# A tower of pair interactions: half of the slots turned, their sums taken by TensorE with 32-column weights of ones

**Profile.** The page is one execution under the profiler, slowest core; times in us unless marked ns, Lnnn a source line. Parts: engine busy times, 40 slices in busy tenths (PEclk is TensorE's granted clock), DMA queues, the critical chain, the costliest instruction groups (busy, mean ns, idle before and its releaser), DMA issues.

```text
span 949.6 us, 17660 instructions
## 1 busy us (share of the span) xinstructions
PE 832.5 (88%) x4484; PEld 502.5 (53%) x4484; DVE 789.3 (83%) x1024; ACT 817.1 (86%) x6304; POOL 488.1 (51%) x526
## 2 busy tenths in 40 slices
PE   2447989999898999989899898999989899998998
PEld 1213636556464654646465563646546365555657
DVE  0349899888989898988998889888989889997793
ACT  0359999889999899998998899998999989998795
POOL 7856565555555455555555455554555555553000
PEclk9659999999999999999999999999999999999999
DMA  4731111101111111111111011111111111110000
GB/s 114 257 115 22 21 22 22 21 18 21 21 21 19 19 21 21 21 20 20 20 22 22 17 21 20 21 19 19 21 21 21 20 19 21 22 21 16 1 2 1
DMA packets 26983, 28.04 MB, mean 30 GB/s; under 512 B 13561, under 2 KB 14594, under 8 KB 26882
## 3 DMA queue, kind: packets, MB, share of 16 engines
q0 software_dynamic: 16384, 16.81, 9.6%
q1 hardware_dynamic: 10498, 10.11, 3.5%
HBM read 26.87 MB, written 0.01 MB: 28 GB/s over the span
## 4 chain that ended last, share of the span: by engine, by line
PE 51%; ACT 20%; DVE 16%; issue 8%; another core or an unknown queue 3%; POOL 2%; DMA 0%; DVEq 0%; POOLq 0%
PE T L462 27%; ACT prod L317 18%; PE psZ L472 15%; DVE prod L376 8%; PE psE L420 5%; DVE z L389 4%; DVE prod_b L376 4%; PE psE L407 2%; POOL E L260 2%; ACT eT L292 1%; PE psE L415 1%; ACT h1T L299 1%; PE T L420 1%; DMA E<-tbl,idx 0%
## 5 line engine op out<-in xcount | busy, mean ns | idle before, releaser
L317 ACT ACTIVATE prod<-prod 128x64 f32<-128x64 f32 x3072 | 737.9, 245 | 31.3 <-issue 13.5
L260 POOL DMA_INDIRECT E<-tbl,idx x512 | 483.1, 944 | 386.1 <-issue 148.9
L317 ACT ACTIVATION_READ_ACCUMULATOR prod<-prod 128x1 f32 x3072 | 584.5, 190 | 18.1 <-issue 17.8
L462 PE MATMUL T<-kst,eT 64*128 64x512 f32 (+5 forms) x2688 | 529.5, 517 | 55.0 <-issue 17.0
L376 DVE TENSOR_TENSOR prod<-T,E 128x1024 f32<-128x1024 f32 x288 | 346.3, 1217 | 66.3 <-PE T L462 60.2
L462 PEld LDWEIGHTS T<-kst,eT 64*128 64x128 f32 x2688 | 238.3, 190 | 255.9 <-issue 167.0
L389 DVE TENSOR_REDUCE z<-prod 128x8 f32<-128x512 f32 (+2 forms) x384 | 242.4, 632 | 0.0
L472 PEld LDWEIGHTS psZ<-ident,prod_b 128*128 128x128 f32 x1024 | 155.1, 259 | 34.9 <-issue 33.0
L472 PE MATMUL psZ<-ident,prod_b 128*128 128x128 f32 x1024 | 166.3, 316 | 0.0
L376 DVE TENSOR_TENSOR prod_b<-T,E 128x1024 f32<-128x1024 f32 x96 | 116.6, 1214 | 0.0
L420 PE MATMUL psE<-zT,w 128*128 128x256 f32 (+1 forms) x256 | 65.4, 402 | 28.4 <-ACT eT L292 27.7
(11 more groups left out here) (26 smaller groups left out, 93.2 us busy)
## 6 DMA issues: line engine op xcount, KB each, us to landing
E<-tbl,idx POOLq DMA_INDIRECT x512
kst<-K_T SPq DMA_DIRECT2D x28, 256.0 KB, 3.1
w<-W_top SPq DMA_DIRECT2D x1, 1024.0 KB
kst<-K_T SPq DMA_DIRECT2D x4, 192.0 KB, 3.2
w<-W_top SPq DMA_DIRECT2D x1, 512.0 KB
z<-dense_ctx SPq DMA_DIRECT2D x16, 8.0 KB
idx<-ids SPq DMA_DIRECT2D x1, 240.0 KB
y_out_dram<-y SPq DMA_DIRECT2D x7, 1.0 KB
```

Of the source, the lines that this page charges most:

```text
L260: nc.gpsimd.indirect_dma_start(out=E[:, u, f, :], out_offset=None, in_=tables[f], in_offset=bass.IndirectOffsetOnAxis(ap=idx[:, t, f:f + 1 ...
L317: last = nc.scalar.activation(x, x, ACT.Copy, accum_out=z[:, t % 2, Z_AT[s] + m:Z_AT[s] + m + 1])
L462: last = nc.tensor.matmul(T[:, s_ring(t, s), x * BANK + m * D:x * BANK + (m + w) * D], eT[rows, i // 2, :], kst[rows, at + m * D:at + (m + ...
```

**Timings so far.**

| | before |
|---|---|
| median of three runs | 949.23 us |
| the profiled execution: its time / its span | 951.41 us / 949.6 us |
| TensorE matmuls (PE) busy | 832.5 us, 88% |
| TensorE weight loads (PEld) busy | 502.5 us, 53% |
| ScalarE (ACT) busy | 817.1 us, 86% |
| VectorE (DVE) busy | 789.3 us, 83% |
| GpSimd (POOL) busy | 488.1 us, 51% |
| chain that ended last, by engine | PE 51%, ACT 20%, DVE 16%, issue 8% |

**Computes.**

```python
e = jnp.stack([tbl_0[ids[:, 0]], ..., tbl_31[ids[:, 31]]], axis=1)      # (2048, 32, 64)
p, q = e[:, ROW_IDX], e[:, COL_IDX]                                    # 496 pairs i < j
z = jnp.einsum('bne,hne,bnh->bn', p, kernel, q)                        # kernel: (64, 496, 64)
h = jnp.concatenate([z, dense_ctx], axis=1)                            # 496 + 16 = 512
h = jnp.maximum(h @ W_top1 + b_top1, 0.0)                              # 512 -> 512
h = jnp.maximum(h @ W_top2 + b_top2, 0.0)                              # 512 -> 256
y = h @ W_top3
```

**Patch.** Sixteen of the 32 slots of a tile are "turned": the pair matrix is the weight and the transposed rows eT stream, so that T holds the 64 values of two pairs on the partitions and the 128 samples along the free dimension. VectorE multiplies with eT in place of E, into a ring of eight buffers. TensorE sums over the partitions with a weight of 32 columns, of which two hold ones for the two halves; four such matmuls of 256 columns go to the four groups of 32 columns, and the 16 turned slots of a tile are accumulated in psZ, four slots at a time in one burst. The 64 accumulating transposes and the buffers prod_b are gone. The other 16 slots (8 cross, 4 first, 4 second) are reduced by VectorE (5 or 4 pairs) and ScalarE (the other 11 or 8); VectorE had 5, 7 or 8 before. The slots are reordered, eT has two buffers, z has two blocks in place of three, and the steps at which transposes and layers run are set anew.

```diff
+TURNED_RING = 8
+BURST = 4
+SUM_LAG = 3
+QUAD = 32
...
+ORDER = ("first second",
+         "turned first turned turned second turned",
+         "cross turned cross first turned cross turned second cross turned",
+         "cross turned cross turned cross turned first turned cross turned second turned turned turned")
+TURNED_BLOCKS = {1: (0,), 2: (1,), 3: (0, 1)}
+CROSS_BLOCKS = {1: (), 2: (0,), 3: (2,)}
...
+            elif kind == "turned":
+                g, a = turned.pop(0)
+                slots.append(((kind, g, h, a), [[(GF * g + 2 * m + x, j) for m in range(GS) for j in f[2 * a:2 * a + 2]]
+                                                for x in (0, 1)]))
...
+def z_columns(slots, dense):
+
+
+    at, k, columns = 0, 0, []
+    upright = sum(len(halves[0]) + len(halves[1]) for (kind, *_), halves in slots if kind != "turned")
+    for (kind, *_), halves in slots:
+        n = len(halves[0]) + len(halves[1])
+        if kind != "turned":
+            columns.append(list(range(at, at + n)))
+            at += n
+        else:
+            columns.append([upright + dense + q % 2 * P + q // 2 * QUAD + 2 * k + j for q in range(n // 2) for j in (0, 1)])
+            k += 1
...
+    UPRIGHT = [s for s in range(NS) if SLOTS[s][0][0] != "turned"]
+    TURNED = [s for s in range(NS) if SLOTS[s][0][0] == "turned"]
+    Z_COLUMNS = z_columns(SLOTS, DC)
+    Z_AT = {s: Z_COLUMNS[s][0] for s in UPRIGHT}
+    DENSE_AT = sum(SIZE[s] for s in UPRIGHT)
+    ZB = (DENSE_AT + DC) // P
...
+    burst_at = {NS * t + TURNED[BURST * n + BURST - 1] + SUM_LAG: (t, n) for t in range(TILES) for n in range(bursts)}
+    evac_at = {NS * t + TURNED[-1] + SUM_LAG: t for t in range(TILES - 1)}
...
-        eT = sb("eT", [P, NF // 2, P], F32)
+        eT = sb("eT", [P, 2, NF // 2, P], F32)
         prod = sb("prod", [P, SHARED_RING, 2 * BANK], F32)
-        prod_b = sb("prod_b", [P, 2, PAIRS, D], F32)
-        z = sb("z", [P, 2, KC * P], F32)
+        prod_t = sb("prod_t", [P, TURNED_RING, 2 * BANK], F32)
+        z = sb("z", [P, 2, ZB * P], F32)
...
-            return {16: 7 if s % 8 == 2 else 8, 12: 5}[SIZE[s]]
+            return {16: 5, 12: 4}[SIZE[s]]
...
+                act.wait_ge(summed, bursts * (t + 1))
+                nc.scalar.activation(zT[:, ZB:KC, at:at + P], psZ[:, 0:2 * P].rearrange("p (k b) -> p k b", b=P), ACT.Copy).then_inc(z_block_out, 1)
...
+                if kind == "turned":
+                    if s == first_turned[h]:
+                        dve.wait_ge(bank_free, ordinal["tr", t, h] + 1)
+                    n = turned_at[t, s] - TURNED_RING
+                    if n >= 0:
+                        dve.wait_ge(summed, n // BURST + 1)
+                    j = (GF * h) // 2 + a
+                    nc.vector.tensor_tensor(place_turned(t, s).rearrange("p (q b) -> p q b", b=P),
+                                            T[:, s_ring(t, s), :].rearrange("p (q b) -> p q b", b=P),
+                                            eT[:, u, j:j + 1, :].broadcast_to([P, 2 * GS, P]), ALU.mult).then_inc(mult_done, 1)
+                    return
...
+            nc.vector.memset(ones[:, :], 0.0).then_inc(ones_0, 1)
+            dve.wait_ge(ones_0, 1)
+            for x in (0, 1):
+                nc.vector.memset(ones[x * D:x * D + D, QUAD - 2 + x:QUAD - 1 + x], 1.0).then_inc(ones_1, 1)
...
+                if kind == "turned":
+                    for m in range(GS):
+                        for x in (0, 1):
+                            rows = slice(x * D, x * D + D)
+                            last = nc.tensor.matmul(T[:, s_ring(t, s), x * BANK + m * P:x * BANK + (m + 1) * P],
+                                                    kst[rows, at + m * P:at + (m + 1) * P], eT[rows, t % 2, GS * g + m, :],
+                                                    start=True, stop=True)
+                    last.then_inc(t_ready, 1)
+                    return
...
-            def sum_chunk(n, hs):
-                if hs.start == 0:
-                    pe.wait_ge(mult_done, batch_end[n] + 1)
-                    if n > 0:
-                        pe.wait_ge(z_block_out, n)
-                for h in hs:
-                    last = nc.tensor.matmul(psZ[:, 0:P], prod_b[:, n % 2, :, h], ident[:, :], is_transpose=True,
-                                            start=(h == 0), stop=(h == D - 1))
-                if hs.stop == D:
-                    last.then_inc(summed, 1)
+            def sum_burst(t, n):
+                pe.wait_ge(mult_done, NS * t + TURNED[BURST * n + BURST - 1] + 1)
+                if n == 0 and t == 0:
+                    pe.wait_ge(ones_1, 2)
+                if n == 0 and t > 0:
+                    pe.wait_ge(z_block_out, t)
+                for k in range(BURST * n, BURST * n + BURST):
+                    p = place_turned(t, TURNED[k])
+                    for c in range(P // QUAD):
+                        last = nc.tensor.matmul(psZ[c * QUAD:(c + 1) * QUAD, 0:2 * P], ones[:, QUAD - 2 - 2 * k:2 * QUAD - 2 - 2 * k],
+                                                p[:, 2 * c * P:(2 * c + 2) * P], start=(k == 0), stop=(k == len(TURNED) - 1))
+                last.then_inc(summed, 1)
```

More of the change, by code:

```diff
@@ L18 @@
 SHARED_RING = 4
[L19 to L29, removed]
-PAUSE_AFTER = 4
[L31 to L35, removed]
+TURNED_RING = 8
[8 more added lines that the diff above has]
+CROSS_BLOCKS = {1: (), 2: (0,), 3: (2,)}
+PAUSE_AFTER = 4
+TR_STEP = (-4, -1, 4, 15)
+TR_STEP_0 = (-1, 1, 4, 15)
+Z_STEP = 8
+MLP_STEP = {("l1", 0): (1, 11), ("l1", 1): (1, 18), ("l1", 2): (1, 21), ("l1", 3): (1, 25),
+            ("l2", 0): (2, 11), ("l2", 1): (2, 18), ("l3", 0): (2, 22)}
+BEFORE_LAST_STEP = MLP_STEP | {("l2", 0): (2, 1), ("l2", 1): (2, 6), ("l3", 0): (2, 11)}
 LAST_STEP = {("l1", 0): 17, ("l1", 1): 19, ("l1", 2): 21, ("l1", 3): 23, ("l2", 0): 25, ("l2", 1): 27, ("l3", 0): 30}
@@ L43, in plan @@
     for h in range(fields // GF):
[L44 to L47, removed]
         f = [GF * h + x for x in range(GF)]
[L49 to L53, removed]
+        cross = [(g, a) for g in CROSS_BLOCKS.get(h, ()) for a in range(GS)]
+        turned = [(g, a) for g in TURNED_BLOCKS.get(h, ()) for a in range(GS)]
+        for kind in ORDER[h].split():
+            if kind == "cross":
+                g, a = cross.pop(0)
+                slots.append(((kind, g, h, a), [[(GF * g + 2 * a + x, j) for j in f] for x in (0, 1)]))
+            elif kind == "turned":
+                g, a = turned.pop(0)
+                slots.append(((kind, g, h, a), [[(GF * g + 2 * m + x, j) for m in range(GS) for j in f[2 * a:2 * a + 2]]
+                                                for x in (0, 1)]))
+            elif kind == "first":
+                slots.append(((kind, h, h, None),
+                              [[(f[x], j) for j in f[2:8]] + [(f[4 + x], j) for j in f[6:8]] for x in (0, 1)]))
+            else:
+                slots.append(((kind, h, h, None),
+                              [[(f[2], j) for j in f[4:8]] + [(f[0], f[1]), (f[4], f[5])],
+                               [(f[3], j) for j in f[4:8]] + [(f[3], f[2]), (f[7], f[6])]]))
+        assert not cross and not turned
     return slots
@@ L95, in dlrm_tower @@
     K_AT = [sum(SIZE[:s]) for s in range(NS)]
-    Z_AT = z_columns(SIZE, DC)
-    DENSE_AT = (KC - 1) * P - DC
-    assert Z_AT[0] == (KC - 1) * P and sum(SIZE[::EVERY]) == PAIRS and all(x == 2 * GF for x in SIZE[::EVERY])
+    UPRIGHT = [s for s in range(NS) if SLOTS[s][0][0] != "turned"]
[4 more added lines that the diff above has]
+    ZB = (DENSE_AT + DC) // P
+    assert DENSE_AT + DC == ZB * P and len(TURNED) == QUAD // 2 and KC == ZB + 2 and len(TURNED) % BURST == 0
     assert sum(SIZE) == NP and NP + DC == KC * P and 2 * D == P and TILES % 2 == 0
@@ L103, in dlrm_tower @@
     first_right = [min(s for s, (k, _) in enumerate(SLOTS) if k[2] == g) for g in range(GROUPS)]
+    first_upright = [min(s for s, (k, _) in enumerate(SLOTS) if k[2] == g and k[0] != "turned") for g in range(GROUPS)]
+    first_turned = {h: min(s for s, (k, _) in enumerate(SLOTS) if k[2] == h and k[0] == "turned") for h in TURNED_BLOCKS}
     last_right = [max(s for s, (k, _) in enumerate(SLOTS) if k[2] == g) for g in range(GROUPS)]
     MLPS = [(2 * x, 2 * x + 1) for x in range(TILES // 2 - 1)] + [(TILES - 2,), (TILES - 1,)]
[L109 to L115, removed]
+    upright_at = {(t, s): len(UPRIGHT) * t + n for t in range(TILES) for n, s in enumerate(UPRIGHT)}
+    turned_at = {(t, s): len(TURNED) * t + n for t in range(TILES) for n, s in enumerate(TURNED)}
+    bursts = len(TURNED) // BURST
+    burst_at = {NS * t + TURNED[BURST * n + BURST - 1] + SUM_LAG: (t, n) for t in range(TILES) for n in range(bursts)}
+    evac_at = {NS * t + TURNED[-1] + SUM_LAG: t for t in range(TILES - 1)}
     uses = []
@@ L120, in dlrm_tower @@
         for g in range(GROUPS):
-            uses.append((max(-1, NS * t + TR_STEP[g]), "tr", t, g))
```

(76 more changed lines are left out.)

**Estimate beforehand.** With ScalarE and VectorE relieved, TensorE was to set the end, near 52 us per tile; with few waits a tile would take about 55.5 us instead of 59.4, 16 x 4 us off, giving 887 us, between 835 and 975 us.

**Effect.** The edit cost 6.6% of the run time.

The changed kernel takes 1011.74 us (median of ten runs, 1009.05 to 1016.81) against 949.71 us before: 1.066 times as long (95% interval 1.0635 to 1.0684). It is 62 us slower, where some 62 us less were forecast.

The account below looks back on a forecast made before the run.

Parts of the forecast that it names:

- ScalarE and VectorE lose 7 us or more per tile and end near 43 us: Reductions per tile: ScalarE's summed pairs fall from 192 to 164 (6.7 us), VectorE's reductions from 15.2 to about 7.4 us.
- Turned slots, with many short products, are nearly free: 1 us per tile: TensorE's products: sixteen of 128 columns replace four of 512 per slot; equal streaming, 1 us per tile allowed for weight loads.
- The sums on the 32-column groups run three to four abreast: TensorE's 128 summing matmuls per tile, replacing 10.2 us of transposes: 31.5 us in sequence, 7.9 us if four overlap.
- The rival: TensorE's sums: two instructions per float32 matmul let only two overlap; 59 us per tile plus waits, some 965 us; slower 0.24.
- TensorE stays near 52 us per tile: TensorE's busy time per tile: with three to four sums at a time it stays near the 52 us before.
- Freed of most waits, a tile takes 55.5 us and not 59.4: Whole tile, with TensorE setting the end: most waits between engines go, saving 4 us on each of 16 tiles.

**Why the prediction was wrong.**

**The main cause.** The change gave VectorE less to do per slot; VectorE releases GpSimd's gathers of the next tile (indirect loads of embedding rows) one per slot; the gathers so came in runs at GpSimd's own pace, 1.25 to 1.5 us apart, and in such runs TensorE and ScalarE halted: they stood idle in the middle of work that waits for nothing, mostly for 0.7 us or twice that, 69 us in all on TensorE and 20 us on ScalarE, counted from start to start. A memset of 0.54 us on GpSimd after each gather, with all of the change's work kept, took the kernel from 1011.7 to 896.0 us and left no halt; with the gathers left out from the third tile on it took 856.7 us. That the gathers cost this time, and that their spacing decides, is shown by the runs. What in the chip passes from a gather to the other engines' instructions is not.

Point by point:

- *ScalarE and VectorE lose 7 us or more per tile and end near 43 us.* Nearly right: both lose 6.5 us, to 44.6 and 42.8 us.
- *Turned slots, with many short products, are nearly free: 1 us per tile.* Right, even high. A turned and a cross slot took 1.95 us together, two cross slots before 1.92 us; and where nothing halts (gathers left out) TensorE is busy with the products for 31.5 us of a tile, against 32.4 us before (records that write T, 310 to 790 us).
- *The sums on the 32-column groups run three to four abreast.* Right: 32 matmuls in 1.86 us, and 7.6 us busy per tile in place of 10.9 us for the transposes. The rival, only two abreast and TensorE full at 59 us, was wrong; the time ended on its side for another reason.
- *TensorE stays near 52 us per tile.* Pessimistic where nothing halts (47.3 us), and 53.5 us in the changed kernel, where records under way last through halts and the clock stood at 1.2 GHz for 61 us in place of 20 us before.
- *Freed of most waits, a tile takes 55.5 us and not 59.4.* This is the step that failed, in two ways. First, relieving the other engines was counted as gain alone: GpSimd, half idle and off the chain of waits, was put at nothing in the sum, though a VectorE with less to do sets its gathers loose. The kernel before with ScalarE and VectorE relieved by as much, and TensorE untouched, took 964.6 us, 1.2% longer, with 52 us of halts on ScalarE. Second, 59.4 us is the span over 16 tiles, with the start and the end of the kernel spread over them. The steady tile before took 55.6 us, so the tile forecast for the change was no gain over it.

That the forecast of 887 us lies near the 896.0 us of the kernel with spaced gathers is partly luck: the gain per tile there is 55.6 - 53.1 = 2.5 us and not 4, and 18 us more come before the fourth tile (it starts at 187.5 us in place of 205.4 before the change). What the rest of the change is worth shows without gathers: left out from the third tile on in both kernels, the change takes 939.2 to 856.7 us, 83 us off.

Other causes were tried. Splitting the cross products of the kernel before, to more TensorE instructions than the changed kernel has, gave 6 us of halts on TensorE (and 1015.0 us, where the clock stood at 1.2 GHz for 72 us; what lowers it is left open). Summing with one column group at a time left 66 us of halts on TensorE and 1008.7 us. Turned products as one matmul of 512 columns in place of four of 128, a third of TensorE's instructions less, left 65 us and 988.6 us. So neither the column groups nor the number of instructions alone makes the halts. The density of the sums is not cleared. With bursts of two slots in place of four TensorE's halts fell to 34 us and the time to 982.0 us, but long runs of gathers (five or more) fell as well, from 38 to 22. With nearly three quarters of the sums left out it took 972.9 us, with 6 us of halts on TensorE, though 35 long runs were left. So gathers close behind each other are needed, as spacing and leaving them out show, but how hard they strike TensorE depends on its own work too; in what way is open.

The warning was in the trace of the kernel before: of its runs of five or more gathers under 1.6 us apart there were seven, and each had its halts on ScalarE; of 265 shorter runs none had.

Open: the halts as I count them come to 89 us on both engines together, partly at the same time, while spacing gave back 116 us and leaving the gathers out 155 us. Two parts of the rest can be named. The count leaves out the first 100 us, where the first tile takes 84.8 us in the changed kernel and 76.1 us with spaced gathers. And between the first 100 us and the last 20 the clock stood at 1.2 GHz for 61 us in the changed kernel, 44 us with spaced gathers and 3 us without gathers; half of each, 31, 22 and 2 us, is an estimate of the most that the lower clock cost. What waits that lengthen in the same stretches add was not separated. With the spaced gathers every second tile still waits for rows at its fifth slot (6.7 us to the next slot on average, against 2.0 us in the tiles between); another pause was not tried, nor the kernel before with spaced gathers.

**What to carry to other kernels.**

Before counting a relieved engine as gain, list what its semaphores release, engines off the chain included, and ask at what pace that work will now come. Idle time inside a run of instructions that wait for nothing, on two engines in the same microseconds, was here neither engine's own doing alone: look at what a third one is doing. And take the cost of a tile from the starts of two steady tiles, not from the span over their number.

**What the hardware showed unexpectedly.**

- Indirect gathers issued back to back (0.94 us busy each, 1.25 to 1.5 us apart) hold up the instructions of TensorE and ScalarE. Runs of five or more had halts in 34 of 38 cases in the changed kernel, runs of up to three in 5 of 77; at 1.66 us apart, with a memset between, there was none in 449 gathers. With nearly three quarters of TensorE's sums left out only 16 of 35 such runs had halts.
- A gather's row shows only its issue. It is busy for 0.95 us, and the chain of the kernel with spaced gathers has 2.32 us from the start of one to the landing of its rows. The Trainium skill says so (Perfetto Trace Analysis, DMA Instruction — SWDGE (GPSIMD): the profiler's end is that of the descriptors' generation, not of the data's movement), and this trace agrees as far as it shows, with rows that land 1.37 us after the gather's record has ended.
- Matmuls with a weight of 128 x 32 on four column groups run about four abreast, though each float32 matmul is two instructions: 58 ns for each instruction of 256 columns, where one with a weight of 128 x 128 takes 246 ns.
